# First attention layer staged by pairs of key heads, with keys placed and maxima moved on chip

## The edit

A stage is now half a batch: two of the four slots j of the keys, each with two key heads, 12 steps, with 21 row units, 12 score units and 12 value units, and the probabilities in four buffers of one unit each. Keys are regrouped so that a stage's two slots lie side by side. For batch 0 the first half's queries and keys are placed in their slots by TensorE products with 0/1 matrices and cast from PSUM by ScalarE and VectorE; the second half and the other batches still go through DRAM, now with three stores and two loads for each half. The maxima are transposed by seven small transpositions straight into the partitions of the three extra rows, and ScalarE copies them. The output product is done once for two batches, with 128 rows of both. The projection of batch 1 stands in stage -1, those of batches 2 and 3 two and four stages later. The mask is loaded and summed in two halves, bf16 fillers of TensorE replace the fp32 ones and stand at other places.

The core of the diff; in some hunks only the new lines are shown:

```diff
-NR = NJ * PW // P
+NR = 7
+FILL = 256
 ROWS = NR * NKV
-UNITS = NT * NJ // 2
+STAGES = 2 * B
...
+EARLY_ROWS = 8
+ROWS_AT = (2, 2, 2, 2, 2, 1, 2, 0, 2, 2, 2, 2)
+FIRST_ROWS_AT = (2, 2, 2, 2, 2, 1, 2, 0, 0, 2, 3, 3)
+EARLY_STEP = 8
+def neg_step(s):
+    return 8 if s == -1 else 9
...
+    for s in range(-2, STAGES + 1):
+        late, early = iter(range(EARLY_ROWS, ROWS)), iter(range(EARLY_ROWS))
+        for t in range(NT):
+            m, rows = (s + 2, early) if t >= EARLY_STEP else (s + 1, late)
+            count = (FIRST_ROWS_AT if s == -1 else ROWS_AT)[t]
+            mine = [(s, t, 0, "row", m, next(rows)) for _ in range(count)]
+            if t == neg_step(s):
+                mine.insert(0, (s, t, 0, "neg", s + 1, 0))
+            units += mine
+            units += [(s, t, 1) + unit for unit in others_at(s, t)]
+    return [unit for unit in units if there(*unit[3:5])]
...
+        def store_k(sp, par):
             for r in range(3):
                 slots, count = slots_of(K_PIECES, r)
-                for h, on in enumerate(HEADS):
-                    sp.dma_start(k_scr[par, h, slots, :, at].rearrange("s d x -> d s x"),
-                                 k_piece[on, r:r + 1, at].to_broadcast([KD // 2, count, at.stop - at.start]))\
-                      .then_inc(k_out, 16)
-        def load_k(sp, par, part):
-            at = chunk(part)
+                sp.dma_start(k_scr[par, slots].rearrange("s d x -> d s x"),
+                             k_piece[:, r:r + 1].to_broadcast([KD, count, S])).then_inc(k_out, 16)
+        def load_k(sp, par, p):
             for h in range(2):
-                sp.dma_start(ks[par][h * HROWS:(h + 1) * HROWS, :, at], k_view[par, h, :, :, at])\
-                  .then_inc(k_in[part], 16)
-        def load_q(sp, b):
+                sp.dma_start(ks[par][rows_of_head(h), 2 * p:2 * p + 2].rearrange("p j s -> p (j s)"),
+                             k_view[par, h, :, 2 * p * S:(2 * p + 2) * S]).then_inc(k_in[p], 16)
...
+            sp.dma_start(ctx_t[0][:, :, chunk(0)], ctx_view[0][:, :, chunk(0)]).then_inc(ctx_first[0], 16)
+            sp.dma_start(place_k[:].rearrange("p r j m -> p (r j m)").bitcast(I32), a["place_k"]).then_inc(place_in, 16)
+            sp.dma_start(place_q[:].rearrange("p r j h m -> p (r j h m)").bitcast(I32), a["place_q"])\
+              .then_inc(place_in, 16)
+            sp.dma_start(ctx_t[0][:, :, chunk(1)], ctx_view[0][:, :, chunk(1)]).then_inc(ctx_first[1], 16)
+            for g in range(PAIRS):
+                sp.dma_start(mask[:, g], a["mask0"][:, g]).then_inc(mask_in[g], 16)
+            sp.dma_start(ctx_t[0][:, :, chunk(2)], ctx_view[0][:, :, chunk(2)]).then_inc(ctx_first[2], 16)
+            sp.dma_start(ident[:], a["ident"]).then_inc(ident_in, 16)
             sp.dma_start(ctx_t[1][:], ctx_view[1]).then_inc(ctx_in, 16)
+            sp.dma_start(mask_sel[:], a["mask_sel"]).then_inc(sel_in, 16)
+            store_q(sp)
+            sp.wait_ge(split_done, splits(0))
+            store_k(sp, 0)
+            sp.wait_ge(q_zeroed, B)
             sp.wait_ge(q_out, STORED)
+            load_q(sp, 0, 1)
             sp.wait_ge(k_out, STORED)
             load_k(sp, 0, 1)
+            sp.dma_start(ks[0][SROWS:MROWS, 2:4].rearrange("p j s -> p (j s)").bitcast(I32),
+                         a["ones_b"][:, 0:S]).then_inc(ones_in, 16)
+            sp.dma_start(ks[1][SROWS:MROWS].rearrange("p j s -> p (j s)").bitcast(I32), a["ones_b"]).then_inc(ones_in, 16)
+            for b in range(1, B):
+                for p in range(2):
+                    load_q(sp, b, p)
+            sp.wait_ge(kv_mm, NKV)
+            sp.wait_ge(ctx_in, 16)
+            sp.dma_start(ctx_t[0][:], ctx_view[2]).then_inc(ctx_in, 16)
+            sp.wait_ge(split_done, splits(1))
+            store_k(sp, 1)
+            sp.wait_ge(k_out, 2 * STORED)
+            for p in range(2):
+                load_k(sp, 1, p)
+            for dst, src in ((bo, a["bo"]), (x_nat, a["x_nat"]), (wo, a["wo"]), (den_sel, a["den_sel"])):
                 sp.dma_start(dst[:], src).then_inc(late_loaded, 16)
+            sp.wait_ge(kv_mm, 2 * NKV)
+            sp.wait_ge(ctx_in, 32)
+            sp.dma_start(ctx_t[1][:], ctx_view[3]).then_inc(ctx_in, 16)
...
+        def place_queries(pe):
+            pe.wait_ge(place_in, 32)
+            pe.wait_ge(q_lo, 1)
+            for j in range(2):
+                for h in range(2):
+                    for r in range(3):
+                        mm = pe.matmul(ps[:, PLACE_Q_BANKS[j], h * QW:(h + 1) * QW], place_q[:, r, j, h],
+                                       qp[:, r, columns(0)], start=(r == 0), stop=(r == 2))
+                mm.then_inc(q_place_mm, 1)
+        def place_keys(pe, c):
+            pe.wait_ge(split_done, c + 1)
+            if c == 2:
+                pe.wait_ge(k_place_act, 1)
+                pe.wait_ge(k_place_dve, 1)
+            for j in range(2):
+                for r in range(3):
+                    mm = pe.matmul(ps[:, PLACE_BANKS[c][j], 0:SC], place_k[:, r, j], k_piece[:, r, chunk(c)],
+                                   start=(r == 0), stop=(r == 2))
+            mm.then_inc(k_place_mm, 1)
         def early_pe(pe):
+            pe.wait_ge(ones_set, 3)
+            keep_clock(pe, ps[:, ACC, 0:512], dense[:, 0:P], dense[:], 9)
             pe.wait_ge(loaded, 48)
             query_rows(pe, 0)
+            query_rows(pe, 1)
             pe.wait_ge(kv_loaded, 32)
+            kv_chunk(pe, 0, 0, FRONT[0])
+            place_queries(pe)
+            kv_chunk(pe, 0, 1, FRONT[1])
             pe.wait_ge(q_add, 2 * G)
+            pe.wait_ge(kv_read, 1)
+            keep_clock(pe, ps[:, FRONT[0], 0:512], dense[:, 0:P], dense[:], 1)
+            place_keys(pe, 0)
+            keep_clock(pe, ps[:, FRONT[0], 0:512], dense[:, 0:P], dense[:], 5)
+            place_keys(pe, 1)
+            kv_chunk(pe, 0, 2, FRONT[0])
+            pe.wait_ge(abs_done, 1)
+            pe.wait_ge(most_done, 1)
+            pe.wait_ge(q_place_act, 1)
+            pe.wait_ge(q_place_dve, 1)
+            for g in range(PAIRS):
+                mm = pe.matmul(ps[0:1, ACC, 0:1], mask_sum[:, g:g + 1], ones[:], start=(g == 0), stop=(g == PAIRS - 1))
+            mm.then_inc(flag_mm, 1)
...
+        def key_copies(dve, c):
+            dve.wait_ge(k_place_mm, c + 1)
+            dve.tensor_scalar(ks[0][:, 1, chunk(c)], ps[0:MROWS, PLACE_BANKS[c][1], 0:SC], ones_rows[0:MROWS], None,
+                              ALU.add)\
+               .then_inc(k_place_dve, 1)
...
+                sp.wait_ge(k_in[1], 32 * (b + 1))
+                store_k(sp, b % 2)
+                sp.wait_ge(k_out, STORED * (b + 3))
+                sp.wait_ge(score_mm, NT * s)
+                load_k(sp, b % 2, 0)
+            if s % 2 == 0 and s >= 2 and b + 1 < B:
+                sp.wait_ge(score_mm, NT * s)
+                load_k(sp, (b + 1) % 2, 1)
...
+        def place_neg(act, m, bank):
+            act.wait_ge(neg_mm, m + 1)
+            n, p = divmod(m, 2)
+            act.activation(q[n][SROWS:MROWS, p], ps[SROWS:MROWS, bank, :].bitcast(BF16)[:, 0:2 * PW], ACT.Copy)\
+               .then_inc(neg_in, 1)
...
+            def scores(t):
                 at, n = tokens(t)
+                unit = NT * s + t
+                if t == 0:
+                    pe.wait_ge(neg_in, s + 1)
+                    if s == 0:
+                        pe.wait_ge(kv_read, 2 * NKV)
+                    if s == 1:
                         pe.wait_ge(ones_in, 32)
                 if unit >= 2:
                     pe.wait_ge(probs_done, unit - 1)
+                for j in range(2):
+                    out = ps[0:n, 2 * (unit % 2) + j, 0:PW]
+                    mm = pe.matmul(out, ks[par][:, 2 * p + j, at], q[b][:, p, j * PW:(j + 1) * PW], start=True,
                                    stop=not with_mask)
                     if with_mask:
                         mm = pe.matmul(out, mask[mask_rows(b), b // 2, at], mask_sel[mask_rows(b)], start=False, stop=True)
                 mm.then_inc(score_mm, 1)
...
+            def values(m, t):
+                n, half = divmod(m, 2)
                 _, rows = tokens(t)
+                unit = NT * m + t
+                if t == 0 and half == 0:
                     pe.wait_ge(vt_read, 2 * (n + 1))
                     if n > 0:
                         pe.wait_ge(acc_read, n)
+                pe.wait_ge(probs_done, unit + 1)
+                for j in range(2):
+                    for h in range(2):
+                        c = 2 * j + h
+                        lhs = vp[n % 2][0:rows, t].rearrange("p k c -> p (k c)")[:, 64 * c + 16 * half:64 * c + 16 * half + 32]
+                        mm = pe.matmul(ps[32 * c:32 * c + 32, ACC, 0:QW], lhs, probs[unit % PROBS][0:rows, j, h],
+                                       start=(t == 0 and half == 0), stop=(t == NT - 1 and half == 1),
+                                       skip_group_check=True)
```

(142 more changed lines are left out.)

457 lines of the change are left out of this document (211 added, 246 removed).

## The program it belongs to

```python
def _gqa_forward(hidden_state, encoder_hidden_state, encoder_attention_mask, Wq, bq, Wk, bk, Wv, bv, Wo, bo, gamma, beta):
    q = hidden_state @ Wq + bq                 # x: (32, 56, 256)
    k = encoder_hidden_state @ Wk + bk         # context: (32, 1500, 256)
    v = encoder_hidden_state @ Wv + bv
    q = q.reshape(b, l, KVH, GROUPS, HD).transpose(0, 2, 3, 1, 4)      # KVH 8, GROUPS 4, HD 8
    k = k.reshape(b, s, KVH, HD).transpose(0, 2, 1, 3)
    v = v.reshape(b, s, KVH, HD).transpose(0, 2, 1, 3)
    scores = jnp.einsum('bkgld,bksd->bkgls', q, k) / sqrt(HD)
    scores = scores + encoder_attention_mask[:, :, None, :, :]         # zeros in these inputs
    attn = jax.nn.softmax(scores, axis=-1)
    out = jnp.einsum('bkgls,bksd->bkgld', attn, v)
    out = out.transpose(0, 3, 1, 2, 4).reshape(b, l, H)
    x = out @ Wo + bo + hidden_state
    mu = jnp.mean(x, axis=-1, keepdims=True)
    var = jnp.var(x, axis=-1, keepdims=True)
    return (x - mu) * jax.lax.rsqrt(var + EPS) * gamma + beta
```

## The kernel as it stood

| | |
|---|---|
| time, median of 3 runs | 464.12 us (462.75 to 464.59) |
| profiled execution | 462.34 us; span of its slowest core 460.5 us, clock 0.931 |
| busy, whole span | PE 403.5, DVE 240.8, ACT 191.9, POOL 70.3 us |
| window 0 to 25 us | PE busy 16.84, DVE 7.19, ACT 10.56; clock 1.00 |
| window 25 to 50 us | PE busy 19.33, DVE 15.04, ACT 5.76; clock 0.57 |
| window 50 to 75 us | PE busy 21.89, DVE 17.44, ACT 3.49; clock 0.84 |
| window 75 to 100 us | PE busy 25.00, DVE 17.11, ACT 13.06; clock 0.84 |
| window 150 to 175 us | PE busy 24.05, DVE 19.47, ACT 13.75; clock 1.00 |
| window 200 to 225 us | PE busy 20.47, DVE 2.40, ACT 15.02; clock 0.89 |

### One profiled run, no edit

The page is one execution under the profiler, slowest core; times in us unless marked ns, Lnnn a source line. Parts: engine busy times, 40 slices in busy tenths (PEclk is TensorE's granted clock), DMA queues, the critical chain, the costliest instruction groups (busy, mean ns, idle before and its releaser), DMA issues. The chain is left out here.

```text
span 460.5 us, 7459 instructions; the slowest of 8 cores (452.7 to 460.5 us)
## 1 busy us (share of the span) xinstructions
PE 403.5 (88%) x2719; PEld 250.0 (54%) x2719; DVE 240.8 (52%) x525; ACT 191.9 (42%) x322; POOL 70.3 (15%) x99
## 2 busy tenths in 40 slices
PE   3959898999999999998789978699999959899873
PEld 2428665433343343333479946445556638699752
DVE  1328587666878778110556924355455410369541
ACT  1542003557646645878034013155545342431121
POOL 9215105002300000000101700200100010105300
PEclk9975596899999999999599979899999999999989
DMA  7958662813612100000299900210100000000000
GB/s 174 320 126 206 172 153 48 267 36 89 168 42 69 36 1 0 3 1 1 73 295 309 307 1 1 84 47 22 49 0 1 1 6 1 0 2 2 0 1 20
DMA packets 23241, 36.09 MB, mean 78 GB/s; under 512 B 6472, under 2 KB 17048, under 8 KB 22808
## 3 DMA queue, kind: packets, MB, share of 16 engines
q1 hardware_dynamic: 23198, 35.54, 27.4%
HBM read 29.91 MB, written 5.57 MB: 77 GB/s over the span
## 5 line engine op out<-in xcount | busy, mean ns | idle before, releaser
L698 DVE TENSOR_REDUCE part_max<-ps_a 128x1 f32<-128x500 f32 x168 | 104.5, 671 | 32.0 <-PE ps_a L575 30.5
L666 ACT ACTIVATE probs<-ps_a 128x896 f32<-128x896 f32 (+1 forms) x96 | 85.1, 916 | 44.0 <-PE ps_a L537 43.0
L575 PE MATMUL ps_a<-ks,q 96*128 96x500 bf16 (+1 forms) x192 | 67.6, 433 | 9.0 <-DMA ks<-k_scr 6.7
L537 PE MATMUL ps_a<-q,ks 99*128 99x448 bf16 (+1 forms) x192 | 52.6, 362 | 1.0 <-ACT probs L666 0.3
L556 PE MATMUL ps_a<-probs,vp 128*32 128x224 f32 (+1 forms) x768 | 46.3, 359 | 0.6 <-ACT probs L666 0.6
L575 PEld LDWEIGHTS ps_a<-ks,q 96*128 96x128 bf16 (+1 forms) x192 | 20.0, 123 | 39.7 <-DVE part_max L698 14.9
L2114 DVE CUSTOM_DVE_ANT_0 f_masked<-ps_c,f_mp 112x432 f32<-112x432 f32 x32 | 18.2, 605 | 29.5 <-PE ps_c L1966 29.5
L556 PEld LDWEIGHTS ps_a<-probs,vp 128*32 128x32 f32 (+1 forms) x768 | 20.0, 109 | 24.1 <-issue 16.3
L257 PE MATMUL ps_a<-ctx_t,wkv 128*128 128x500 f32 x48 | 26.3, 692 | 4.5 <-DMA ctx_t<-in_ctx_t 4.0
L120 PEld LDWEIGHTS ps_a<-wkv 128*128 128x128 f32 x104 | 27.0, 273 | 5.2 <-issue 2.7
L537 PEld LDWEIGHTS ps_a<-q,ks 99*128 99x128 bf16 (+1 forms) x192 | 16.7, 102 | 22.6 <-ACT probs L666 8.1
(11 more groups left out here) (296 smaller groups left out, 641.0 us busy)
## 6 DMA issues: line engine op xcount, KB each, us to landing
ctx_t<-in_ctx_t SPq DMA_DIRECT2D x3, 1500.0 KB, 11.1
ks<-k_scr SPq DMA_DIRECT2D x24, 187.5 KB, 3.6
kept_mlp_w<-in_mlp_w SPq DMA_DIRECT2D x2, 1024.0 KB, 8.8
k_scr<-k_piece SPq DMA_DIRECT2D x6, 281.2 KB, 4.7
ctx_t<-in_ctx_t SPq DMA_DIRECT2D x3, 500.0 KB, 7.3
mask<-in_mask SPq DMA_DIRECT2D x1, 1500.0 KB, 16.6
k_scr<-k_piece SPq DMA_DIRECT2D x8, 187.5 KB, 5.1
c_context<-in_ctx_t SPq DMA_DIRECT2D x4, 375.0 KB, 3.3
```

The costliest lines, as they stand in the source:

```text
L537: mm = pe.matmul(out, ks[par][0:MROWS, 2 * pair + i, at], q[b][0:MROWS, 2 * pair + i], start=True, stop=not with_mask)
L575: mm = pe.matmul(out, q[n][0:SROWS, j, cols], ks[which][0:SROWS, j, chunk(c)], start=True, stop=not with_mask)
L666: act.activation(probs[t % 2][0:n, pair].rearrange("p i h n -> p i (h n)"), ps[0:n, bank:bank + 2, 0:PW], ACT.Exp).then_inc(probs_done, 1)
L698: dve.tensor_reduce(part_max[:, r, c:c + 1], ps[:, bank, 0:SC], AX_X, ALU.max).then_inc(row_read, 1)
```

## A guess before measuring

TensorE was taken to bound the first layer once scores begin, keeping pace with VectorE's reductions before. 24 us earlier scores less moved work gave 12 us net, plus up to 3 from the clock: 464 - 14 = 450 us, range 441 to 460.

## Timing with the edit

Faster: a run takes 3.9% less time than it did.

The kernel takes 446.21 us (445.81 to 448.95, 4 runs) against 463.90 us before (462.75 to 464.59, 4 runs): the ratio is 0.961 (0.956 to 0.966), 17.7 us faster. The profiled execution took 446.14 us; its slowest core, 4, spans 444.3 us.

What follows compares the result with a forecast made beforehand.

Steps and rivals of the forecast that it cites:

- the sum: First layer: 24 - 5 - 6 - 4 + 4 - 1 = 12 us net, plus up to 3 us from the clock; 464 - 14 = 450 us.
- Row products start near 25 us: Start of the first layer: TensorE places the first pair's keys, so rows start near 25 us instead of 31.50 us.
- First score near 53 us: First layer: 29 row units, key and value work and maxima precede the first score, near 53 us, 24 us earlier.
- A unit ahead of the scores costs 0.7 us: Stretch before the first score: 29 row units at 0.7 us each, VectorE reducing each in 671 ns.
- Moved row units cost 5 us, and 1 us for stage borders: TensorE-bound stretch of scores: 23 row units at about 0.22 us add 5 us; stage borders add 1 us.
- Up to 3 us from a higher clock ahead of the scores: Stretch before the first score: a higher clock saves up to 3 us on top of the net 12 us.
- Price of a unit moved: First layer's row units: 0.7 us each ahead of the scores, about 0.22 us each in the TensorE-bound stretch.
- Projection 6 us, maxima 4 us, output product -4 us: TensorE-bound stretch: three projection chunks add 6 us, 56 transpositions for four add 4, two fewer output products return 4.
- What follows the layer only shifts: Rest of the program after the first layer: it shifts with the layer, giving 464 - 14 = 450 us.
- The other side, waits of 5.7 us for keys at five of the eight borders between half batches: Stage borders: second-pair keys and queries through DRAM make TensorE wait 5.67 us at five, losing 28 us, about 478 us.

## Looking back

### Why the prediction was right

The forecast was 450 us (441 to 460), faster with a chance of 0.90; measured were 446.2 us, 17.7 us faster where 14 were forecast. The main cause is the one that it named: the first score, from which TensorE bounds the layer, starts at 51.0 us in place of 75.6, because 29 units of row products stand ahead of it and not 52 (a unit is the product of 128 query rows with 500 tokens, of which VectorE takes the maximum), and because the first of them needs no keys from DRAM. A part of it is given back by work that moved among the scores. Two things in the sum did not happen as it had them: the gain of 2 us from a higher clock is not shown, as the clock fell among the first scores, and 2.6 us came from the back-to-back scores, which the sum left out. That the total came so close is in that part luck. Step by step:

- **Row products start near 25 us.** They start at 24.4 us, from 31.9. With the keys and queries of the first half sent through DRAM again they started at 30.6 us and the layer's last denominator came 5.7 us later: the start counts nearly in full.
- **First score near 53 us.** It came at 51.0 us. The stretch from the first row product shrank from 43.3 to 26.9 us; I had 28.
- **A unit ahead of the scores costs 0.7 us, as VectorE needs 671 ns for its reduction.** This term was too large. The reductions overlap and start 0.59 us apart, and thirteen more units ahead made the first score 7.6 us later, 0.58 us each. In the kernel before it was TensorE and not VectorE that set the pace for the 27 us at 1.2 GHz: it needed 0.74 us for a unit with its two fp32 fillers (core 0).
- **Moved row units cost 5 us, and 1 us for stage borders.** Scores and rows together cost only 2.9 us more of TensorE's time between the first score and the last denominator. What was missing from the sum is that the scores of two token tiles are now issued back to back. With them apart again the stretch took 2.6 us more, so the 23 moved units themselves cost about 2.9 + 2.6 = 5.5 us, near the 5 of the sum. The whole stretch takes 7.8 us more where the sum had 12.
- **Up to 3 us from a higher clock ahead of the scores, 2 of them in the sum.** The mean granted clock between the first row product and the first score is 0.73 before and 0.75 after (0.79 when measured again); the stretch holds 14 us at 1.2 GHz where it held 24, mostly because it is shorter. With the bf16 fillers left out, the last denominator came 3.3 us later, but all of that arose ahead of the first row product. Behind the first score the clock turned against the change: its first 6 us are at 1.2 GHz on all eight cores, where seven of the eight were at 2.4 GHz before, some 3 us of TensorE's work (an estimate). On balance no gain of the clock is shown; what it gave ahead lies within the 3.1 us left open below.
- **Price of a unit moved.** I took 0.7 us ahead of the scores against 0.22 us among them. With thirteen more units ahead, the first score came 7.6 us later and the stretch behind it was 4.3 us shorter: 0.58 against 0.33 us. The order is worth about half of what I had put on it per unit, 6 us for the 23 units if the price holds for all (13 were tried). Some 1.8 of the 4.3 us come from the clock, as the low level then falls on units ahead of the scores; without that a unit among the scores costs 0.19 us (an estimate).
- **Projection 6 us, maxima 4 us, output product -4 us.** TensorE's timeline has +6.5, +2.9 and -3.8 us. The transpositions cost 0.07 us each, 0.48 us for seven.
- **What follows the layer only shifts.** Not quite. On the median core the rest took 238.6 us in place of 236.0, and stayed at 238.2 to 239.9 us in the other variants whose times can be compared. Where these 2.6 us arise was not settled.
- **Median and slowest core.** The median core's span fell by 13.9 us; the slowest core's, for which the 14 us were forecast, by 16.2 us. Before, the cores reached the first score between 72.3 and 77.8 us, the slowest with the clock at 1.2 GHz from 73 us on; after, between 49.6 and 51.6 us. The sum was built on the slowest core's rows, but did not count that spread as a gain.
- **The other side, waits of 5.7 us for keys at five of the eight borders between half batches.** None occurred: the waits of TensorE in the first layer hold no line for keys from DRAM.

The measured prices give an account of the layer: 7.5 us of earlier start at 5.7/6.2 make 6.9, 23 units at 0.25 make 5.8, the scores' grouping 2.6, the output product less the transpositions of the maxima 0.9. That is 16.2 us of the 16.8 by which the last denominator came earlier, but it does not prove the shares. The first two are scaled up from smaller steps, and two things are not in it: three projection chunks that moved behind the first score, where they cost 6.5 us, and the units at 0.74 us in place of 0.58 in the kernel before. Of the 16.4 us by which the stretch ahead of the first score shrank, 23 units at 0.58 us explain 13.3; how the other 3.1 us divide between the projection, the clock and the lighter fillers was not tried.

The grouping of values is no gain over the kernel before, which had 16 value products in a row too, but the change could have lost it. A stage of half the heads has 8 a tile. Issued tile by tile, scores and values both, the kernel took 459.1 us at the least, no less than the kernel before on that chip (458.8 us); its last denominator came at 210.0 us against 214.2. Without the pairing of token tiles, most of the gain would have been lost: 4.2 of the 16.8 us were left at the end of the layer, and nothing clear in the whole time.

### What to carry to other kernels

- Where one engine bounds the body and another the lead-in, cut the stage so that the least work stands ahead of the first bounding instruction. The gain is the difference between a unit's price ahead (0.58 us here) and in the body (0.33 us), not the whole of the former. Take the price ahead from the distance between two starts (0.58 us), not from the recorded duration (0.67 us).
- When a stage is made smaller, look at what becomes short groups on TensorE. Pair tiles so that products of one shape and type stay together.
- Look at where the low clock falls: here it fell on the first scores only after the change, where it cost TensorE some 3 us (an estimate).
- Look at the slowest core and at the median: a lead-in that differs between cores costs the slowest one.

### What the hardware showed

- **Passing into and out of the value products costs TensorE some 0.20 us.** These are fp32 products with 32 columns of weights between bf16 products with 128. With the scores apart in both, 96 groups of 8 value products in place of 48 groups of 16 made the stretch of the scores 9.5 us longer (158.5 against 149.0 us). In the timeline two groups of 8 cost 0.15 us more than one of 16, and a bf16 group behind which values follow takes 0.08 us longer. The Trainium skill, page "TensorEngine Tiling (Array Packing)", section "Key Properties", says that a change of the tiling mode drains TensorE. The trace agrees that the passage costs, 0.20 us, but the type changes at the same place, and no run here parts the two.
- **VectorE's reductions overlap.** A reduction of 128 x 500 fp32 from PSUM is recorded with 671 ns, but six in a row take 3.60 us, so one starts every 0.59 us. At a granted clock of TensorE of 0.50 it is the same, five in 3.02 us.
- **The bf16 fillers won 3.3 us, ahead of the first row product.** Without them the clock of core 2 was at 1.2 GHz from 20 to 25 us instead of 2.4, four projection products took 3.70 us instead of 1.94, and the last denominator came 3.3 us later. The run left out all of them, nine at the start, six among the placements and those behind the row units, so it does not say which were needed. Behind the first row product it shows no gain from them: the stretch to the first score took 25.9 us without them and 26.9 and 26.1 us in two measurements with them.
